# Decoder kernel, first stage: zero products on TensorE during the load, two weights loaded first, one GpSimd sum later in its order

**Trace summary.** The page is one execution under the profiler, slowest core; times in us unless marked ns, Lnnn a source line. Parts: engine busy times, 40 slices in busy tenths (PEclk is TensorE's granted clock), DMA queues, the critical chain, the costliest instruction groups (busy, mean ns, idle before and its releaser), DMA issues. The chain is left out here.

```text
span 924.7 us, 18868 instructions
## 1 busy us (share of the span) xinstructions
PE 829.3 (90%) x6842; PEld 520.3 (56%) x6842; DVE 662.3 (72%) x2303; ACT 396.8 (43%) x776; POOL 51.3 (6%) x56
## 2 busy tenths in 40 slices
PE   2889997997799999994799999997999998889995
PEld 2656775885344544553357777785435344345664
DVE  6777865346886878878445546566887799789994
ACT  1444443322043535442574333432244454346777
POOL 1231221000000000001000000004000000000000
PEclk8999999999699999997899999998999999999999
DMA  9600002000000000000000000000000000000001
GB/s 325 231 2 2 2 3 92 1 0 1 1 2 1 2 1 2 2 1 1 0 1 2 1 2 1 1 1 1 1 2 1 1 1 2 1 1 1 23 25 46
DMA packets 11947, 18.21 MB, mean 20 GB/s; under 512 B 2640, under 2 KB 8400, under 8 KB 11472
## 3 DMA queue, kind: packets, MB, share of 16 engines
q1 hardware_dynamic: 11856, 17.00, 5.2%
HBM read 14.90 MB, written 2.10 MB: 18 GB/s over the span
## 5 line engine op out<-in xcount | busy, mean ns | idle before, releaser
L1248 ACT ACTIVATE xa_w<-xa_ps 103x1024 f32<-103x1024 f32 (+1 forms) x96 | 92.5, 1021 | 81.6 <-PE xa_ps L1186 62.9
L1155 PE MATMUL xa_ps<-xa_kb,xa_qt 32*128 32x308 f32 x512 | 77.5, 478 | 9.8 <-DVE xa_mx L1011 5.0
L1011 DVE CUSTOM_DVE_ANT_0 xa_junk<-xa_ps,xa_far 128x154 bf16<-128x154 f32 x256 | 63.7, 316 | 16.1 <-PE xa_ps L1155 16.0
L998 DVE TENSOR_SCALAR xa_pen<-xa_ps 128x616 bf16<-128x616 f32 x64 | 50.9, 795 | 25.6 <-PE xa_ps L1155 25.5
L1011 DVE CUSTOM_DVE_ANT_0 xa_junk<-xa_ps,xa_pen 128x154 bf16<-128x154 f32 x256 | 66.1, 313 | 2.2
L1170 PE MATMUL xa_ps<-xa_qt,xa_kb 32*103 32x512 f32 (+1 forms) x384 | 57.0, 622 | 4.3 <-ACT xa_w L1248 2.7
L1155 PEld LDWEIGHTS xa_ps<-xa_kb,xa_qt 32*128 32x128 f32 x512 | 33.2, 188 | 45.6 <-issue 39.0
L1200 PE MATMUL xa_ps<-xa_w,xa_vb 103*32 103x512 f32 (+1 forms) x384 | 50.6, 596 | 0.4
L1916 PE MATMUL bn_ps<-bn_hs,diag 128*128 128x512 f32 x96 | 47.8, 611 | 3.3 <-DVE bn_hs L1842 3.3
L1200 PE MATMUL xa_ps<-xa_w,w_den_rows 103*32 103x512 f32 (+1 forms) x384 | 50.2, 592 | 0.0
L1011 DVE DVE_READ_ACCUMULATOR2_ANT xa_mx<- 128x1 f32 x512 | 43.1, 84 | 0.0
(11 more groups left out here) (293 smaller groups left out, 1731.3 us busy)
## 6 DMA issues: line engine op xcount, KB each, us to landing
x_res<-in_x SPq DMA_DIRECT2D x4, 512.0 KB, 5.5
w_bw<-in_bw SPq DMA_DIRECT2D x2, 1024.0 KB, 5.8
out_x<-x_res SPq DMA_DIRECT2D x4, 512.0 KB, 3.2
w_w<-in_w SPq DMA_DIRECT2D x2, 512.0 KB, 6.3
w_decay<-in_decay SPq DMA_DIRECT2D x1, 1024.0 KB, 8.2
w_ctx<-in_ctx SPq DMA_DIRECT2D x1, 616.0 KB, 9.4
w_x_wq<-in_x_wq SPq DMA_DIRECT2D x2, 256.0 KB, 8.1
w_x_wk<-in_x_wk SPq DMA_DIRECT2D x2, 256.0 KB, 8.0
```

Of the source, the lines that this page charges most:

```text
L998: nc.vector.tensor_scalar(pen[u % 3][:, m * 2 * PAIR:(m + 1) * 2 * PAIR].rearrange("p (g k) -> p g k", g=2), ps[:, at:at + 2, 0:PAIR], 0.0 ...
L1011: ins = nc.vector.tensor_tensor_reduce(junk[:, at * CTX:(at + 1) * CTX], ps[:, bank("M", m, u) + h // 2, off:off + CTX], mask, 1.0, -3e38, ...
L1155: ins = nc.tensor.matmul(ps[:, bank(st, n, u) + g, 0:PAIR], qt[i % 2][r, kk * BLK + s * P:kk * BLK + (s + 1) * P], kb[b][kk][r, :], start= ...
L1248: nc.scalar.activation(w[(u * 3 + n) % 5][0:MT[n], h * 2 * BLK:(h + 1) * 2 * BLK].rearrange("p (g n) -> p g n", g=2), ps[0:MT[n], at:at + ...
```

**Starting point.**

| what | value |
|---|---|
| time, median of 3 runs | 927.25 us (926.93 to 929.24) |
| the profiled execution's own time | 926.48 us |
| its span, first to last instruction | 924.7 us |
| mean granted TensorE clock | 0.968 |
| busy: TensorE, VectorE, ScalarE, GpSimd | 829.3, 662.3, 396.8, 51.3 us |

**Reference program.**

```python
def _L0_attn_ref(x, norm_g, norm_b, qw, kw, vw, ow, ob, ffn_norm_g, ffn_norm_b, w1, b1, w2, b2):
    residual = x
    xn = channel_group_norm(x, norm_g, norm_b, H)          # mean and variance over (D // H, T)
    q = l2_normalize(xn @ qw.T)
    k = l2_normalize(xn @ kw.T)
    v = xn @ vw.T
    ...
    sim = jnp.einsum('bhnd,bhmd->bhnm', qh, kh) * scale
    sim = sim * dmask[None]                                # gamma_h ** (n - m), causal
    yh = jnp.einsum('bhnm,bhmd->bhnd', sim, vh)
    y = yh.transpose(0, 2, 1, 3).reshape(B, T, D)
    y = y @ ow.T + ob
    x = residual + y
    xn = channel_group_norm(x, ffn_norm_g, ffn_norm_b, H)
    h = jax.nn.silu(xn @ w1.T + b1)
    return residual + (h @ w2.T + b2)
...
x = x + _L0_attn_ref(_layernorm(x, axis=-1), ...)
x = x + _L0_xattn_ref(_layernorm(x, axis=-1), ctx_1024, ctx_1024, ...)
...
```

**Change tried.** Seven products of zeros, 128x128 by 128x512, are put ahead of TensorE's first wait, and two more behind the first group-norm product; they read GpSimd's cleared value tiles and write bank `U`, which nothing reads before it is written again. `kw` and `qw` leave `SECOND` and are loaded ahead of it under a semaphore of their own, for which `k` and `q` on TensorE now wait; the wait for `SECOND` goes to `K`. GpSimd's `v` moves from before `s` and `d`, one block ahead, to behind them, in the same block.

```diff
 FIRST = ("group_mean", "gn1")
-SECOND = ("ob", "ob_col", "vw", "qw", "kw", "ow", "parity", "decay", "k_decay", "q_decay", "chunk_decay", "same_head",
+PROJECTIONS = ("kw", "qw")
+SECOND = ("ob", "ob_col", "vw", "ow", "parity", "decay", "k_decay", "q_decay", "chunk_decay", "same_head",
           "b2", "gn2", "w1", "b1", "w2")
...
-    "POOL": "Y1-- Y2-- Y3-- Y0- v+ s d",
+    "POOL": "Y1-- Y2-- Y3-- Y0- s d v",
...
             load_named(R, A, sp, FIRST, R.s_c)
+            load_named(R, A, sp, PROJECTIONS, R.s_k)
             load_named(R, A, sp, R.second, R.s_r)
...
+            pe.wait_ge(cleared, 1)
+            for _ in range(7):
+                nc.tensor.matmul(ps[:, U, :], vp[0][:, 0:P], vp[1][:, 0:512], start=True, stop=True)
             pe.wait_ge(R.s_i, 16)
...
                     gn1.mix(pe, n, ps[:, 0 if n else KV, :])
+                    if n == 0:
+                        for _ in range(2):
+                            nc.tensor.matmul(ps[:, U, :], vp[0][:, 0:P], vp[1][:, 0:512], start=True, stop=True)
...
                     m0, w, signal = (0, "qw", q_ready) if st == "q" else (2, "kw", k_ready)
-                    pe.wait_ge(R.s_r, R.all_r)
+                    pe.wait_ge(R.s_k, 16 * len(PROJECTIONS))
...
                 elif st == "K":
+                    pe.wait_ge(R.s_r, R.all_r)
                     pe.wait_ge(ktok_saved, c)
```

More of the change, by code:

```diff
@@ L1990, in program @@
         R.s_x = [ctx.enter_context(nc.semaphore(f"x{i}_loaded")) for i in range(NB)]
-        R.s_i, R.s_c, R.s_r, R.s_w, R.s_b = (ctx.enter_context(nc.semaphore(n)) for n in (
-            "ident_loaded", "first_loaded", "layer0_loaded", "weights_loaded", "lent_loaded"))
+        R.s_i, R.s_c, R.s_k, R.s_r, R.s_w, R.s_b = (ctx.enter_context(nc.semaphore(n)) for n in (
+            "ident_loaded", "first_loaded", "projections_loaded", "layer0_loaded", "weights_loaded", "lent_loaded"))
         R.second = [n for n in R.order if n in SECOND]
-        R.third = [n for n in R.order if n not in FIRST + SECOND + LENT and n != "ident"]
+        R.third = [n for n in R.order if n not in FIRST + PROJECTIONS + SECOND + LENT and n != "ident"]
         R.all_r, R.all_w = 16 * len(R.second), 16 * len(R.third)
```

**Estimate beforehand.** A chain of waits with one block in flight and a slow, late TensorE bound the kernel. About 4.4 us sooner at the first chunk, less 0.4 us for bias sums, gave 923.2 us, 8 chances in 10 between 920.8 and 925.8 us.

**Outcome.** About level: a run takes 0.32% less time than it did.

In 18 runs of each, side by side, the kernel took 925.55 us (923.2 to 928.05) where the kernel before took 928.09 us; the ratio is 0.9968, with an interval of 0.9958 to 0.9979, so about 3.0 us are gained (1.9 to 3.9); the two medians lie 2.5 us apart, the two means 3.05 us. The span of the profiled execution fell from 924.7 to 921.7 us.

The account below looks back on a forecast made before the run.

Parts of the forecast that it names:

- the size of the head's gain: Ahead of the first chunk: queries end near 26.8 us instead of 31.17 us, so the chunk starts about 4.4 us sooner.
- The terms: In the head: zeros end near 10.2 us, normalised block 1.0 us sooner, keys from 18.3 us taking 3.6 us.
- what bound the head: Before the first chunk: TensorE's key product, ending at 26.29 us, and the second block's norm, ending at 26.59 us.
- the price of the bias sums among the chunks: GpSimd's bias sums, moved to lie among the chunks, were to give back 0.4 us of the gain.
- the way to the slower side: Bias sums beside state updates cost 2 us in each of three blocks, 6 us; time about 928.9 us; slower given 0.04.

**Why the prediction was right in the total, and where its steps missed.**

The prediction was 923.2 us, 4.05 us under 927.25 us, with a range of 920.8 to 925.8 us. Measured were 925.55 us, 0.25 us inside the range, and a gain of 0.32% or 3.0 us (1.9 to 3.9), clear of no change, about a quarter smaller than forecast, and with an interval that just misses the forecast gain. Side by side the kernel before took 928.09 us, 0.84 us over the time that the forecast started from.

**The main cause of the gain.** GpSimd's bias sums no longer run beside the layer norm of the third block of tokens (which the prediction calls the second). That norm had taken 4.87 us instead of 1.38 us, and through it VectorE's next statistics and a root in ScalarE's list came late, in front of ScalarE's copies of the keys. With the whole change the copies start at 24.53 us instead of 28.66 us and the first chunk's score product at 30.34 us instead of 34.47 us, 4.13 us sooner; nearly all of it is the norm (3.49 us) and the normalised block that comes sooner (0.66 us). With zeros and early weights kept but the sums put back, the copies started at 28.27 us, though the keys were done at 22.47 us, the first chunk at 34.17 us, and the time ratio was 1.0006. With the sums moved alone the ratio was 0.9995, no change in time either: the keys, still done only at 26.82 us, then held ScalarE, and more was lost behind the head. So it takes both, and the zeros and early weights pay on top of the moved sums: counted from the landing of the tokens, the first chunk came 1.4 us sooner with the sums moved alone, 2.4 us with the weights as well, 3.9 us with the seven zeros, and 4.4 us with all.

**Right: the size of the head's gain.** Forecast were 4.4 us at the first chunk; measured were 4.40 us from the landing of the tokens, 4.13 us from the start of the span. The terms held nearly: the zeros came to the faster pace and ended at 9.69 us (10.2 forecast), the normalised block came 0.66 us sooner (1.0 forecast), the keys started at 18.95 us (18.3 forecast) and took 3.60 us, the norm 1.38 us.

**Missed: what bound the head.** The prediction took the keys' end on TensorE (26.29 us) and the end of the norm (26.59 us) for the two binding ends. By that, moving the sums alone should have freed 0.3 us; it freed 1.3 us with the keys as late as before. Binding was ScalarE's fixed order: its copies of the keys stood behind a root that hung on the norm. That the 4.4 us came out all the same is partly luck. Both routes run over the shortened norm, since the queries too stand behind the third block's transposes on TensorE: the queries ended 4.14 us sooner, ScalarE's root came 4.14 us sooner, and the prediction had worked out the first only.

**Missed: the price of the bias sums among the chunks, 0.4 us.** This is the main mis-sized term; measured were 1.25 us, in one place. The last block's sum runs beside three VectorE steps on two columns, in front of a chunk's scores, and two of them lasted 1.00 and 0.57 us instead of 0.16 us. With that one sum moved ahead they took 0.16 us, the lead over the kernel before stayed at 4.7 us, and the kernel took 923.01 us, ratio 0.9952. The sums of the other blocks cost nothing there; one that left its old place won 0.38 us, since a pair of state updates took 0.41 us instead of 0.79 us.

**Missed: a term not in the sum.** The feed-forward's first output product took 5.98 us instead of 5.38 us, the granted clock 0.59 instead of 0.72 in the stretch around it. It took 5.38 us again with the zeros left out, and 5.83 us with the sums moved alone, so that the change causes it is not shown. The two losses left 2.73 us of a lead of 4.48 us; the span of the traced execution ended 3.0 us sooner.

**Did not come: the way to the slower side.** 6 us were priced for bias sums stretching state updates. The sum follows the decay on GpSimd, and as it began the update beside the decay was at its end (2.41 us, as before); VectorE's larger steps behind it read PSUM and were not stretched.

In the last block a VectorE step with two SBUF inputs ended at 124.11 us, the GpSimd sum beside it at 124.09 us. This agrees with the Trainium skill, "SBUF — State Buffer", section "SBUF: two separate sides": the two engines share a pair of ports under an exclusive lock, held for the whole instruction, and it names VectorE instructions with two SBUF inputs.

The same fourteen instructions of zeros, started at 1.87 us each time, took 7.82 to 8.80 us in five kernels. This agrees with the Trainium skill, "TensorE: Matmul & The Clock Gate", section "What's actually happening", by which the moment of the change of clock varies from run to run.

**What to carry to other kernels.**

Before crediting a late stage to the engine that computes it, look at what stands in front of its consumer in that engine's own list: here copies on ScalarE stood behind a tiny root of 0.30 us that was itself late, and their data had been ready for 2.4 us (5.8 us with the zeros and early weights but the sums put back). When work moves off one engine's way, walk along the list of its new neighbours for small steps on SBUF that stand on a chain, and place it beside steps that read PSUM. Products of zeros pay only if nothing else holds the consumer and if the clock is up when the real work starts, which one trace cannot promise.

**What the runs showed of the hardware that was not expected.**

- VectorE steps on 128x2 elements lasted up to 1.00 us beside a GpSimd sum of 128x1024, and ended with it to within 0.02 us; steps reading PSUM beside the same sums kept their time (128x256, 0.48 us in both kernels).
- Products of zeros bring TensorE to the upper level like others, at an uncertain moment: the fourteen instructions from 1.87 us on began 0.86 us apart and ended 0.43 us apart, and took 7.82, 7.91, 8.62, 8.80 and 8.21 us in five kernels. (The pace shows this; the column of the granted clock reads 1.00 over the whole stretch.) The four behind the group norm took 3.44, 3.66, 2.44 and 1.96 us: the granted clock was 0.50 from 15.4 to 18.4 us in the first, and 1.00 throughout in the last.
- The keys behind those four took 3.60 us where they followed at once, 3.67 us behind a wait of 1.10 us in a run whose clock had stayed at 1.00, and 5.42 us behind a wait of 2.25 us in a run whose clock had fallen at 16.9 us.
- A short stretch of VectorE beside GpSimd may cost twice: with the sums moved alone TensorE's clock fell to 0.63 and 0.52 for 4 us behind the stretched steps, and without the zeros it was at 0.50 from 127.3 to 130.7 us, while in the kernel with the whole change it stayed at 1.00. That the stretch is the cause is not shown, and what decides it is open.
